# Two chosen experts per batch in the third feed-forward, and a reordered opening and side work in three cross-attentions

### Which function is being tuned?

```python
# layer 0: context attention, 16 heads of 8; layers 2 and 3: 16 heads of 32 and of 64
att = softmax(einsum('bhqd,bhkd->bhqk', q, k) * scale); y = einsum('bhqk,bhkd->bhqd', att, v)

def _L2_ffn_ref(x, W1, b1, W2, b2, Wr, br, gamma, beta):     # third feed-forward
    B, S, D, F, E, TOP_K = (4, 256, 128, 512, 8, 2)
    rw = softmax(x.mean(axis=1) @ Wr + br, axis=-1)          # one row per batch
    rw_tok = repeat(rw, S, axis=0)
    tk_w, tk_i = top_k(rw_tok, TOP_K)
    tk_w = softmax(tk_w, axis=-1)
    h = gelu(einsum('nd,edf->enf', x_flat, W1) + b1[:, None, :], approximate=False)
    expert_out = einsum('enf,efd->end', h, W2) + b2[:, None, :]
    cw = einsum('nk,nke->ne', tk_w, one_hot(tk_i, E))
    out = einsum('ne,end->nd', cw, expert_out)
    y = out + x
    return layernorm(y) * gamma + beta
```

### What was edited?

In layer 2's feed-forward `batch_experts` takes the place of `experts`: the router writes the numbers of the two chosen experts of each batch (`ids`) and their weights (`gates`), and each of 8 (batch, pick) pairs loads that expert's weights by number and runs it on the 256 tokens of its batch. In `cross_context` only the first four pair products are made ahead of the first queries; the others follow after the first score blocks, the second unit's queries stand at ticks 3 and 5, the second Q of the first unit has a bank of its own, M stands a tick later, and in layer 3 the sums stand two ticks earlier with the reciprocals two ticks apart. In `cross_units` DVE makes the first unit's keys in place of POOL, and Z, M and V stand 1, 1 and 3 ticks later.

```diff
-            misc.append((at + 14, "Z", f - 1, 0))
+            misc.append((at + 15, "Z", f - 1, 0))
         if f + 1 < U:
-            misc.append((at + 17, "M", f + 1, 0))
+            misc.append((at + 18, "M", f + 1, 0))
         if f < U and f // NG + 1 < B:
-            misc.append((at + 20, "V", f // NG + 1, f % NG))
+            misc.append((at + 23, "V", f // NG + 1, f % NG))
     by_act = [0]
     for m in misc:
         by_act.append(by_act[-1] + (m[1] in "QKV"))
...
                     nc.gpsimd.tensor_scalar(KT[:, 0:T], KF[:, 0:T], mask[:, 0:1], None, ALU.mult).then_inc(kq_turn, 1)
-                    pool.wait_ge(kq_turn, 2 * u + 1)
+                    pool.wait_ge(kq_turn, max(1, 2 * u))
                     if u >= 4:
                         pool.wait_ge(st_mm, (u - 3) * TICKS)
                     for j in range(4):
                         r = slice(32 * j, 32 * j + 32)
                         nc.gpsimd.tensor_tensor(Qz[u % 4][r, j, :], KF[r, 0:T], KT[r, 0:T].bitcast(F32), ALU.subtract).then_inc(q_done, 1)
+                    if u == 0:
+                        continue
                     pool.wait_ge(evac_done, by_act[q_at + 1 + len(CW)])
                     pool.wait_ge(q_done, 4 * u + 4)
                     nc.gpsimd.tensor_scalar(KT[:], KF[:, T:T + TCE], mask[:, 1:2], None, ALU.mult).then_inc(kq_turn, 1)
-                    pool.wait_ge(kq_turn, 2 * u + 2)
+                    pool.wait_ge(kq_turn, 2 * u + 1)
                     nc.gpsimd.tensor_tensor(Kst[u % 4][:], KF[:, T:T + TCE], KT[:].bitcast(F32), ALU.subtract).then_inc(k_done, 1)
                     if u >= 4:
                         normalise(u - 4)
...
                 dve.wait_ge(consts, 9)
+                dve.wait_ge(evac_done, by_act[1 + len(CW)])
+                dve.wait_ge(q_done, 4)
+                nc.vector.tensor_scalar(KT[:], KF[:, T:T + TCE], mask[:, 1:2], None, ALU.mult).then_inc(first_turn, 1)
+                dve.wait_ge(first_turn, 1)
+                nc.vector.tensor_tensor(Kst[0][:], KF[:, T:T + TCE], KT[:].bitcast(F32), ALU.subtract).then_inc(k_done, 1)
                 s_at = 0
                 m_at = 0
...
 
-    misc = [(-1, "Q", u, k) for u in range(2) for k in range(2)]
+    NORM, EVERY = (8, 1) if values else (6, 2)
+    misc = [(-1, "Q", 0, 0), (-1, "Q", 0, 1), (3, "Q", 1, 0), (5, "Q", 1, 1)]
     if values:
-        misc += [(2 * k + 1, "V", 0, k) for k in range(len(VG))]
+        misc += [(2 * k + 7, "V", 0, k) for k in range(4)]
     misc += [(15, "M", 0, 0)]
+    if values:
+        misc += [(2 * k + 9, "V", 0, k) for k in range(4, len(VG))]
     for f in range(U + 1):
         at = (f + 1) * TICKS
         if f + 2 < U:
             misc += [(at + 2, "Q", f + 2, 0), (at + 2.5, "Q", f + 2, 1)]
         if f >= 1:
-            misc.append((at + 8, "N", f - 1, 0))
+            misc.append((at + NORM, "N", f - 1, 0))
         if f + 1 < U:
-            misc.append((at + 14, "M", f + 1, 0))
+            misc.append((at + 15, "M", f + 1, 0))
         if values and f % 2 == 0 and f + 2 < U:
             misc += [(at + 18 + 2 * k, "V", f // 2 + 1, k) for k in range(4)]
         if values and f % 2 == 1 and f + 1 < U:
...
         by_act.append(by_act[-1] + (m[1] in "QV"))
         by_dve.append(by_dve[-1] + (m[1] == "Q"))
-    END = (U + 1) * TICKS + 12
+    END = (U + 1) * TICKS + 14
     block_at = {(u + 1) * TICKS + 2 * PB[k][1] + 2: (u, k) for u in range(U) for k in range(NB)}
-    recip_at = {(u + 2) * TICKS + 9 + k: (u, k) for u in range(U) for k in range(NR)}
+    recip_at = {(u + 2) * TICKS + NORM + 1 + EVERY * k: (u, k) for u in range(U) for k in range(NR)}
...
+        p_pair = [g.bank[0], g.bank[4], g.bank[5], g.bank[3], g.bank[4], g.bank[5]]
         p_z = g.bank[6][:, 0:ZW]
-        p_x = g.bank[7]
         names = ["ctx_in0", "ctx_in1", "consts", "w_split", "pair_mm", "pair_sb", "misc_mm", "evac_done", "q_low", "s_mm", "max_done", "negm_done",
...
+            def room(n):
+
+                return p_st[0] if n == 1 else g.bank[7]
+
             def misc_free(eng, n):
 
-                if n >= 1:
+                if n >= 2:
                     _, kind, u, _ = misc[n - 1]
                     if kind == "Q":
...
-                for n in range(4):
+
+                def pair(n):
                     for k in range(4):
                         h = 4 * n + k
-                        mm = nc.tensor.matmul(g.bank[n][:, k * CC:(k + 1) * CC], w["wqk"][:, h, 0:C], w["wqk"][:, h, C:C + CC], start=True, stop=True)
+                        mm = nc.tensor.matmul(p_pair[n][:, k * CC:(k + 1) * CC], w["wqk"][:, h, 0:C], w["wqk"][:, h, C:C + CC], start=True, stop=True)
                     mm.then_inc(pair_mm, 1)
-                if not values:
-                    for n in range(2):
-                        for k in range(8):
-                            h = 8 * n + k
-                            mm = nc.tensor.matmul(g.bank[4 + n][h % 2 * CC:h % 2 * CC + CC, k // 2 * C:(k // 2 + 1) * C], w["wvT"][:, h, :], w["wo"][:, h, :],
-                                                  start=True, stop=True, skip_group_check=True)
-                        mm.then_inc(pair_mm, 1)
-                pe.wait_ge(w_split, NSPLIT)
-                pe.wait_ge(pair_sb, NPAIR)
-                pe.wait_ge(consts, 4)
+
+                def pair_out(n):
+                    for k in range(8):
+                        h = 8 * n + k
+                        mm = nc.tensor.matmul(p_pair[4 + n][h % 2 * CC:h % 2 * CC + CC, k // 2 * C:(k // 2 + 1) * C], w["wvT"][:, h, :], w["wo"][:, h, :],
+                                              start=True, stop=True, skip_group_check=True)
+                    mm.then_inc(pair_mm, 1)
+                pair(0)
+                pe.wait_ge(pair_sb, 2)
                 m_at = 0
                 s_at = 0
 
...
                         s_at += 1
+                    if tick == 0:
+                        pe.wait_ge(q_low, 2)
+                        for n in range(1, 4):
+                            pair(n)
+                    if tick == 2:
+                        pe.wait_ge(w_split, NSPLIT)
+                        pe.wait_ge(consts, 4)
+                        if not values:
+                            for n in range(2):
+                                pe.wait_ge(pair_sb, 2 * n + 4)
+                                pair_out(n)
+                        pe.wait_ge(pair_sb, NPAIR)
                     while m_at < len(misc) and misc[m_at][0] <= tick:
                         project(m_at)
...
-                for n in range(4):
+
+                def keep_pair(n):
                     act.wait_ge(pair_mm, n + 1)
-                    for s in range(2):
-                        nc.scalar.copy(ms[:, 4 * n:4 * n + 4, s * CC:(s + 1) * CC],
-                                       g.bank[n][:, 0:4 * CC].rearrange("p (h c) -> p h c", c=CC)).then_inc(pair_sb, 1)
-                if not values:
-                    for n in range(2):
-                        act.wait_ge(pair_mm, 5 + n)
-                        nc.scalar.copy(w_out[:, 4 * n:4 * n + 4, :], g.bank[4 + n][:].rearrange("p (k c) -> p k c", c=C)).then_inc(pair_sb, 1)
+                    if n < 4:
+                        for s in range(2):
+                            nc.scalar.copy(ms[:, 4 * n:4 * n + 4, s * CC:(s + 1) * CC],
+                                           p_pair[n][:, 0:4 * CC].rearrange("p (h c) -> p h c", c=CC)).then_inc(pair_sb, 1)
+                    else:
+                        nc.scalar.copy(w_out[:, 4 * n - 16:4 * n - 12, :], p_pair[n][:].rearrange("p (k c) -> p k c", c=C)).then_inc(pair_sb, 1)
+                keep_pair(0)
                 m_at = 0
 
                 def evacuate(n):
                     _, kind, u, k = misc[n]
                     act.wait_ge(misc_mm, n + 1)
+                    p_x = room(n)
...
                         m_at += 1
+                    if tick == -1:
+                        for n in range(1, 4 if values else 6):
+                            keep_pair(n)
 
             @block.vector
...
 
+def batch_experts(nc, name, g, srcT, w1, b1, w2, ids, gates, dst):
+
+    FC, N = 4, 2 * B
+    with Space(nc, name) as sb:
+        w1s, w2s, b1s = sb("w1", [P, N, FC * P]), sb("w2", [P, N, FC * C]), sb("b1", [P, N, FC])
+        hT = [sb(f"hT{k}", [P, FC, T]) for k in range(2)]
+        p_up = [g.bank[s] for s in range(4)]
+        p_dn = [g.bank[4], g.bank[5]]
+        with stage(nc, name, *[f"w_in{i}" for i in range(N)], "up_mm", "h_done", "down_mm", "added") as (
+                block, *w_in, up_mm, h_done, down_mm, added):
+            @block.sync
+            def _(sp):
+                for i in range(N):
+                    b, k = i // 2, i % 2
+                    e = bass.ds(sp.value_load(ids[0:1, k, b:b + 1], min_val=0, max_val=E - 1), 1)
+                    sp.dma_start(w1s[:, i, :], w1[e, :, :].rearrange("a k t -> (a k) t")).then_inc(w_in[i], 16)
```

(71 more changed lines are left out.)

### Where does the old version spend its time?

The page is one execution under the profiler, slowest core; times in us unless marked ns, Lnnn a source line. Parts: engine busy times, 40 slices in busy tenths (PEclk is TensorE's granted clock), DMA queues, the critical chain, the costliest instruction groups (busy, mean ns, idle before and its releaser), DMA issues. The chain is left out here.

```text
span 2759.1 us, 37994 instructions
## 1 busy us (share of the span) xinstructions
PE 2197.5 (80%) x13092; PEld 1479.2 (54%) x13092; DVE 1489.8 (54%) x3426; ACT 1251.5 (45%) x2593; POOL 1229.7 (45%) x639
## 2 busy tenths in 40 slices
PE   2768999996966566418999999649789999999967
PEld 1545666654545344316776777336565555555446
DVE  2665777773454577465666666141355556565422
ACT  2553777772233255113666666314234444454412
POOL 1526455520012000012999999700017777777730
PEclk8896999997977798757999999869869999999978
DMA  6000000000140052241000000001110000000010
GB/s 197 1 25 12 1 13 1 1 1 6 40 155 3 24 133 51 45 147 36 1 19 1 19 2 1 5 10 45 42 48 1 20 6 1 25 1 1 1 51 19
DMA packets 54335, 83.54 MB, mean 30 GB/s; under 512 B 30348, under 2 KB 38428, under 8 KB 52464
## 3 DMA queue, kind: packets, MB, share of 16 engines
q1 hardware_dynamic: 54160, 81.30, 10.1%
HBM read 48.05 MB, written 20.64 MB: 25 GB/s over the span
## 5 line engine op out<-in xcount | busy, mean ns | idle before, releaser
L1176 POOL TENSOR_TENSOR l3cross_acc<-l3cross_PT,l3cross_acc 128x1024 f32<-128x1024 f32 (+1 forms) x176 | 417.2, 2371 | 92.2 <-ACT l3cross_PT L1326 68.3
L1176 POOL TENSOR_TENSOR l2cross_acc<-l2cross_PT,l2cross_acc 128x1024 f32<-128x1024 f32 (+1 forms) x176 | 419.3, 2382 | 25.5 <-ACT l2cross_PT L1326 0.4
L1373 DVE TENSOR_REDUCE l3cross_mx<-bank 128x1 f32<-128x400 f32 (+1 forms) x512 | 265.1, 562 | 137.7 <-PE bank L1270 130.3
L1326 ACT ACTIVATE l3cross_PT<-bank 128x512 f32<-128x512 f32 (+1 forms) x416 | 244.0, 599 | 197.7 <-PE bank L1260 186.3
L1006 DVE TENSOR_REDUCE l0cross_mx<-bank 128x1 f32<-128x400 f32 (+1 forms) x512 | 258.7, 564 | 127.9 <-PE bank L931 127.2
L1373 DVE TENSOR_REDUCE l2cross_mx<-bank 128x1 f32<-128x400 f32 (+1 forms) x512 | 268.1, 565 | 94.4 <-PE bank L1270 88.2
L1326 ACT ACTIVATE l2cross_PT<-bank 128x512 f32<-128x512 f32 (+1 forms) x416 | 244.0, 599 | 123.5 <-PE bank L1260 115.2
L974 ACT ACTIVATE l0cross_PT<-bank 128x512 f32<-128x512 f32 (+1 forms) x416 | 228.8, 605 | 109.8 <-PE bank L922 109.4
L1242 PE MATMUL bank<-l3cross_PT,l3cross_raw 128*64 128x512 f32 (+1 forms) x832 | 201.7, 638 | 1.1 <-ACT l3cross_PT L1326 0.7
L931 PE MATMUL bank<-l0cross_K,l0cross_Q 128*128 128x400 f32 (+1 forms) x512 | 184.0, 393 | 9.5 <-POOL l0cross_K L850 8.9
L1270 PE MATMUL bank<-l3cross_hi_lo,l3cross_Qh 128*128 128x400 f32 (+1 forms) x512 | 182.3, 397 | 11.1 <-DVE l3cross_mx L1373 10.9
(11 more groups left out here) (537 smaller groups left out, 4292.1 us busy)
## 6 DMA issues: line engine op xcount, KB each, us to landing
ctx_tok<-split_tok SPq DMA_DIRECT2D x4, 1248.0 KB
l1cross_tok<-ctx_tok SPq DMA_DIRECT2D x4, 1248.0 KB
ctx_tok<-l2split_tok SPq DMA_DIRECT2D x4, 1248.0 KB
l2self_Q<-l2self_HIQ SPq DMA_DIRECT2D x32, 128.0 KB, 2.5
l2self_K<-l2self_HIK SPq DMA_DIRECT2D x32, 128.0 KB, 2.5
ctx_hi_lo<-split_hi_lo SPq DMA_DIRECT2D x4, 801.0 KB
l0cross_hi_lo<-ctx_hi_lo SPq DMA_DIRECT2D x4, 801.0 KB, 4.4
l1cross_hi_lo<-ctx_hi_lo SPq DMA_DIRECT2D x4, 801.0 KB
```

Source lines behind the costliest of these rows:

```text
L1176: nc.gpsimd.tensor_tensor(o[0:r, :, :], x, y, ALU.add).then_inc(added, 1)
L1326: nc.scalar.activation(PT[0:r, tile % NP, 2 * hp:2 * hp + 2, :].rearrange("p h q -> p (h q)"), p_st[n % 3][0:r, :], ACT.Exp, scale=scale). ...
L1373: nc.vector.tensor_reduce(mx[u % 2][:, j, a, c:c + 1], p_s[s_at % 3][:, 0:CW[c]], AX.X, ALU.max).then_inc(max_done, 1)
```

### How long did it take before?

| | before |
|---|---|
| median of 3 runs | 2758.88 us |
| profiled execution, own time | 2760.9 us |
| its span in the trace | 2759.1 us |
| PE, PEld busy | 80%, 54% |
| DVE, ACT, POOL busy | 54%, 45%, 45% |
| mean granted clock of TensorE | 0.876 |
| layer 2 experts, first L1870 matmul to the end of PE's work | 1865.1 to about 1979.8 us |
| its weights: issue at 1860.99 us; DMA in the stretch 1860 to 1867 | 153 GB/s |
| l0cross, last K read out to the first L931 matmul | 210.2 to 218.45 us |
| l2cross, first L1185 to first L1270 matmul | 1240.11 to 1259.90 us |
| l3cross, first L1185 to first L1270 matmul | 2000.89 to 2024.28 us |

### Faster or slower?

New time over old: 0.956, so faster.

| | before | after |
|---|---|---|
| median | 2758.85 us (4 runs) | 2636.89 us (2630.11 to 2647.19, 4 runs) |
| ratio to before | | 0.956, 95% interval 0.9528 to 0.9591 |
| span in the trace, mean granted clock | 2759.1 us, 0.876 | 2635.9 us, 0.880 |
| l0cross: last self-attention product to first maximum | 25.6 us | 20.9 us |
| l0cross: first exponential to the last product of exponentials and values (steady part) | 384.5 us | 374.5 us |

The kernel took 122 us less. All lengths in the table are differences of start times in the two traces. The experts gave 82.3 us of it, layer 0's attention 14.7, layer 2's 10.5 and layer 3's 16.8 us.

The account below looks back on a forecast made before the run. TensorE was taken to bound every stretch the change touches; savings of 77 (experts), 16 (openings), 4 (layer 0 keys) and 18 us (steady ticks) sum to 115, of which 112 were taken: 2647 us, between 2630 and 2667.

Parts of the forecast that it names:

- the openings: Starts of l2cross and l3cross: 19.8 and 23.4 us to the first score block fall to about 9; 7 and 9 us saved.
- the steady ticks: Layer 3's M (17.2 us) and layer 0's V (13.0 us) wait less; 18 of 30 us saved.
- Experts: Layer 2's experts: about 115 us fall to 29, less 9 us for small terms; 77 us saved.
- a quarter of the token rows in a quarter of the time: Layer 2's experts: 8 x 256 of 8 x 1024 token rows are kept, so the work takes about 29 us.
- the allowance of 8 us for start, loads and clock: Layer 2's experts: 8 us for weights requested after the router, loads barely hidden behind matmuls, and first products at half clock.
- the forecast's 114.7: Layer 2's experts before the change: down and up products take about 114.7 us end to end, barely waiting.
- The loads by number: Layer 2's experts, slower case: eight pairs each wait over 15 us for weights; 2770 us if reordering gains nothing; slower 0.01.
- the pair products and queries put off run inside the first ticks and give back a third to a half: Openings of l2cross and l3cross: the postponed work returns that share of the gain, leaving 7 and 9 us saved.
- First keys of layer 0 on VectorE: Layer 0's opening: the first unit's keys on VectorE halve the wait of 8.9 us; 4 us saved.
- later places and spread reciprocals: Steady ticks: they remove most of M's and V's waits, but some return as other TensorE waits; 18 of 30 us saved.

### Why was the prediction right in its total and wrong in two of its terms?

The prediction said 2647 us; the measured median is 2636.9, 122 us less than before. That it came within 10 us is in part luck: the openings gave 8 us less than forecast and the steady ticks 11 us more. The main cause is the experts of layer 2. Before, every one of 8 experts ran on all 1024 tokens and TensorE was busy with it without a break, 58.5 us of down products and 57.8 of up products. Running only the two chosen experts of each batch on its 256 tokens leaves 15.4 and 17.3 us. With this part of the change alone the kernel took 2679.15 us against 2757.75, 78.6 us less.

The prediction's ground for all terms was that TensorE bounds the kernel in every stretch that the change touches. It held for the experts, where TensorE was busy 113.79 us before of the 113.8 us from the first product to the last, and not for the openings.

- **Experts, forecast 77 us saved, measured 82.3 in the traces and 78.6 alone.** The step, a quarter of the token rows in a quarter of the time, was right. Of its terms the allowance of 8 us for start, loads and clock was too large: the products took 30.6 us from the first to the last (1842.6 to 1873.2 us) where a quarter of the 113.8 before (1865.1 to 1978.9 us, 0.9 us less than the forecast's 114.7) is 28.4, and the first weights kept TensorE waiting 6.9 us where they kept it 6.0. The first products did run at half clock (0.50 from 1843 to 1846 us). The loads by number, the way in which the kernel could have become slower, follow one another every 2.1 us where a pair needs 3.5 us of matmuls, and TensorE waited for weights at no later pair.
- **Openings of the context attentions, forecast 16 us saved, measured 7.9.** This step failed: "the pair products and queries put off run inside the first ticks and give back a third to a half". The first score block came 12.3 and 15.9 us sooner (7.5 us after the first pair product in both, where about 9 was forecast), but the first exponential, which ends the opening, only 4.8 and 3.1 us sooner. So 61% and 81% were given back. The stretch behind the first score block was full before the change, and on VectorE too, not on TensorE alone: in layer 3 VectorE was busy 23.98 us of the 25.4 us between first score block and first exponential with the maxima of the blocks, and TensorE stands as busy 24.53 us at a granted clock of 0.50 while its weight loads waited for VectorE 9.2 us. With pair products and queries in between, VectorE waited 9.9 us for score blocks and the stretch grew to 38.1 us. That VectorE paces it fits these waits; no run separates it from TensorE's half clock. With the old openings put back into the changed kernel the first exponentials stood 4.7 and 3.2 us later.
- **First keys of layer 0 on VectorE, forecast 4 us, measured 4.7.** On GpSimd the two operations took 4.34 and 3.56 us, on VectorE 1.06 and 1.83 us, and the wait of the first score block fell from 8.9 to 3.8 us. The Trainium skill, Trainium Architecture — The Big Picture, in "The five engines, in one table", puts streaming elementwise work on GpSimd at half VectorE's speed; the subtraction agrees (1.9 times), the multiplication by a mask was 4.1 times slower, so there the measurement decides.
- **Steady ticks, forecast 18 us, measured 29.4** (10.0 in layer 0, 5.7 in layer 2, 13.7 in layer 3). Right in sign, wrong in mechanism for layer 3, and without a term for layer 2. The forecast was that later places and spread reciprocals remove most of the 17.2 us that M, the matmul that folds the maxima in, waits for the reciprocals in layer 3. That wait fell to 13.7 us only. Most of the time came from TensorE's clock: after the thinly busy ticks ahead of M it fell from 2.4 to 1.2 GHz, with each of 14 M's before and with 10 of 14 after, and the mean granted clock of the stage rose from 0.95 to 0.97. The same matmuls kept TensorE busy 550.4 us in place of 560.1, which is 9.7 of the 13.7 us. The Trainium skill, TensorE: Matmul & The Clock Gate, Part 1, says that the gate is set by how busy the array has been recently; the trace agrees at the fall at 2100 us of the kernel before, where TensorE was busy 2.61 us of the 4 us before it, and it does not show this in the opening of layer 3, where the clock stayed at 0.50 while TensorE stands as busy 24.53 us of 25.4. What decides at a single M is open: after the change one M came without a fall behind 2.85 busy us of 4.
  The two moves of layer 3 work against each other. With M a tick later and the sums at their old places the stage took 574.7 us, with the sums spread and M at its old place 604.7 us, with both moves 581.0 us and with neither 594.7. In layer 2, where M waited 1.8 us only, M's later place gave 3.8 us (490.3 us with it put back, against 486.5), and the new opening 1.6 us. In layer 0 the wait of V's matmul for the folds went from 13.0 us to nothing, and TensorE met a wait for exponentials in its place, 12.2 us where 3.6 stood. V's later place without the later M and Z gave 379.2 us, with them 374.5 us, where Z's matmul waited 1.8 us for the last keys in place of 6.9; with M and Z later and V at its old place the stage took 388.7 us.

Against the forecast sum of 115 us saved, of which 112 were taken, the stages gave 5 us more in the experts, 8 less in the openings, 1 more in the keys and 11 more in the steady ticks: 124 us, of which the spans of the two traces show 123 and the medians 122. The range of 2630 to 2667 us held the median. Not settled: whether the changed kernel with only the sums' move taken back would be 6 us faster as a whole. Its stage was measured at 574.7 us, but in a kernel that also had layer 0's old Z and M, 4.7 us worse, and that took 2638.67 us.

### What carries over to other kernels?

Work moved off a stage's opening into its first ticks is paid again where those ticks are full already. Read which engines are busy at the place of arrival, which of them stands still while the moved work runs, and at which clock, before counting the gain at the place of departure. In a software pipeline that shares one bank among side jobs, a job's wait depends on the distance in ticks to the last reader of the job before it (22.7 us at 1 tick, 17.2 and 13.7 at 2, 8.3 at 3, for M in layer 3), so moving the readers apart can cost what moving the job gains. And a wait of 1 us in TensorE that recurs each unit can cost more than itself, if the clock falls with it: compare stretches by granted clock and not only by waits.

### What did the runs show of the hardware?

- The clock of a stage in steady state followed the program's places closely: 0.95 in three kernels with M at 14 and the last reciprocal at 12 (594.6, 594.7, 594.8 us), 0.97 in three with M at 15 and the last reciprocal at 13 (581.0, 581.2, 581.3 us), 0.98 in the one with M at 15 and the last reciprocal at 12 (574.7 us), and 0.94 in the one with M at 14 and the last reciprocal at 13 (604.7 us).
- A fall of the clock in that stage lasted 3 to 7 us. It came with M's that had waited 1.1 us (14 of 14 before) and 0.9 us (10 of 14 after), and with 4 of the 14 that mostly waited 0.5 us in the kernel with M at 15 and the last reciprocal at 12.
- TensorE ran the opening of l3cross before at 0.50 from the first pair product to the first exponential, while the profile has it busy for 24.53 of the last 25.4 us. A score block of 400 columns stands there with 0.54 us, and with 0.35 us at the full clock of the steady part.
- Whole-kernel times of the changed kernels spread more than a stage's: 2630.1 us came with a mean granted clock of 0.883 and 2647.2 us with 0.875. So effects of 5 to 10 us were read from the stage's length rather than from medians.
